# Wider state products and scans in the first block of a selective state space stage, with a quarter of the products on GpSimd

**Profile.** The page is one execution under the profiler, slowest core; times in us unless marked ns, Lnnn a source line. Parts: engine busy times, 40 slices in busy tenths (PEclk is TensorE's granted clock), DMA queues, the critical chain, the costliest instruction groups (busy, mean ns, idle before and its releaser), DMA issues. The chain is left out here.

```text
span 2147.7 us, 34463 instructions
## 1 busy us (share of the span) xinstructions
PE 1451.7 (68%) x12500; PEld 800.3 (37%) x12500; DVE 1375.1 (64%) x2434; ACT 937.0 (44%) x1728; POOL 750.4 (35%) x804
## 2 busy tenths in 40 slices
PE   5589933335776399138888349444549879879999
PEld 3344412223554343015555223200114434434666
DVE  1166677774334667837777774399899889889110
ACT  1255422222111153225555334333339868868454
POOL 0033300000000533034343100066568688688543
PEclk8655566666888599559999669755659989989999
DMA  1255300001000054165554223579856546534000
GB/s 69 88 197 207 145 20 0 0 0 44 0 0 2 38 177 146 43 128 83 99 92 83 38 70 90 131 176 229 210 148 147 128 98 159 126 89 109 1 11 11
DMA packets 147472, 194.81 MB, mean 91 GB/s; under 512 B 106527, under 2 KB 111583, under 8 KB 134272
## 3 DMA queue, kind: packets, MB, share of 16 engines
q1 hardware_dynamic: 147332, 192.92, 35.5%
HBM read 146.46 MB, written 23.36 MB: 79 GB/s over the span
## 5 line engine op out<-in xcount | busy, mean ns | idle before, releaser
L2438 POOL TENSOR_TENSOR mf_st<-mf_st,mf_c_rep 128x1024 f32<-128x1024 f32 x128 | 301.3, 2354 | 335.5 <-DVE mf_st L2512 335.5
L2512 DVE TENSOR_TENSOR_SCAN mf_st<-mf_dA,mf_u_ps 128x512 f32<-128x512 f32 x256 | 310.5, 1213 | 0.0
L2340 PE MATMUL mf_y_ps<-mf_st,c_consts 128*32 128x512 f32 x512 | 157.0, 803 | 169.8 <-POOL mf_st L2438 124.0
L2623 ACT ACTIVATE mf_dA<-c_dt,c_neg_a 128x496 f32<-128x496 f32 x256 | 167.1, 701 | 108.1 <-DVE mf_st L2512 107.6
L2382 PE MATMUL mf_eh<-mf_parts,mf_w 128*128 128x512 f16 x768 | 198.5, 397 | 18.9 <-POOL mf_parts L2461 9.6
L2402 PE MATMUL mf_ey<-mf_w,mf_hid 128*128 128x256 f16 x1536 | 192.8, 277 | 0.0
L2506 DVE TENSOR_TENSOR mf_u_ps<-mf_st,mf_b_ps 128x512 f32<-128x512 f32 x256 | 177.8, 695 | 17.8 <-DMA mf_st<-xs 6.5
L2465 POOL TENSOR_TENSOR mf_hid<-mf_g,mf_hid 128x512 f16<-128x512 f32 x128 | 148.2, 1158 | 101.2 <-ACT mf_g L2640 101.1
L2402 PEld LDWEIGHTS mf_ey<-mf_w,mf_hid 128*128 128x128 f16 x1536 | 152.6, 100 | 50.0 <-issue 6.3
L1058 POOL TENSOR_SCALAR mg_we<-mg_we 128x2048 f32<-128x2048 f32 x2 | 10.8, 5384 | 431.8 <-DMA mg_we<-in_l_we 431.8
L2637 ACT ACTIVATE mf_hid<-mf_eh,c_vecs 128x512 f16<-128x512 f32 x128 | 87.9, 687 | 112.3 <-PE mf_eh L2382 111.8
(11 more groups left out here) (470 smaller groups left out, 2894.2 us busy)
## 6 DMA issues: line engine op xcount, KB each, us to landing
mf_st<-xs SPq DMA_DIRECT2D x64, 1024.0 KB, 7.1
a_ctx_t<-in_ctx_t SPq DMA_DIRECT2D x16, 1024.0 KB, 6.6
a_ctx_n<-in_ctx_n SPq DMA_DIRECT2D x16, 1024.0 KB, 4.9
mo_raw<-in_l_w SPq DMA_DIRECT2D x16, 512.0 KB, 3.7
ws<-mo_split SPq DMA_DIRECT2D x32, 256.0 KB, 2.3
mf_w<-ws SPq DMA_DIRECT2D x32, 256.0 KB, 9.0
xs<-mi_xc SPq DMA_DIRECT2D x16, 256.0 KB, 4.2
zs<-mi_sz SPq DMA_DIRECT2D x4, 1024.0 KB, 6.8
```

Source lines behind the costliest of these rows:

```text
L2340: m = e.matmul(y_ps[T * j:T * j + T, :], c.pick[:, gg, :], st[u % RING][:, j, :], start=(gg == 0), stop=(gg == 3))
L2438: e.tensor_tensor(half(u, h), half(u, h), over(c_rep[u // UNITS % 2][:, :], [P, 2, BT], 1), ALU.mult).then_inc(hcs("done"), 1)
L2512: e.tensor_tensor_scan(st[u % RING][:, j, :], dA[:, n % AHEAD, :], u_ps[j % 2][:, :], 0.0, ALU.mult, ALU.add).then_inc(hs("done"), 1)
L2623: e.activation(by_batch(dA[:, n % AHEAD, :])[:, :, 1:], dt, ACT.Exp, scale=c.neg_a[:, at:at + 1]).then_inc(dAs("done"), 1)
```

**Timings so far.**

| what | us |
|---|---|
| time, median of 3 runs (2148.16 to 2151.17) | 2149.32 |
| the profiled execution: time / span | 2149.31 / 2147.7 |
| VectorE busy (share of the span) | 1375.1 (64%) |
| TensorE matmuls busy | 1451.7 (68%) |
| ScalarE busy | 937.0 (44%) |
| GpSimd busy | 750.4 (35%) |
| scans of the last stage (L2512), 256 of them | 310.5 |
| products with B (L2506), 256 | 177.8 |
| products with C (L2438), 128 | 301.3 |

**Computes.**

```python
def step(h, ts):                      # scanned over 32 times, for 64 sequences
    dt, B_t, C_t, x_t = ts
    dA = jnp.exp(A[None] * dt[:, :, None])
    dBx = dt[:, :, None] * B_t[:, None, :] * x_t[:, :, None]
    h = dA * h + dBx
    y = jnp.einsum('bdn,bn->bd', h, C_t) + D * x_t
    return (h, y)
...
y = y * jax.nn.silu(z)
y = y @ out_proj_w.T + out_proj_b
r = y + residual                      # then a layer norm
...
h = jax.nn.gelu(jnp.einsum('nd,edh->neh', xf, w1) + b1, approximate=False)
y = jnp.einsum('neh,ehd->ned', h, w2) + b2
out = (y * norm_g[:, None, None]).sum(axis=1)
```

**Modification.** In the first block the decay factors of half a unit (1024 columns) are written into PSUM, one half in the two banks `eh`, the other in `ey`. The product with B and the scan work on half a unit at a time and in place in `st`. Of every fourth unit (3, 7, 11, 15) GpSimd makes the whole product (2048 columns), two slots ahead, in front of that slot's first product with C; it first scales its own copy of B in `b_rep`. The fetch of the next block's B moves from slot 8 to slot 13 and waits for the last of these products. Blocks two to four keep the old form with renumbered counts. The helper `done(sem, k, n)` makes a counted semaphore.

```diff
@@ -2188,8 +2188,9 @@
         sb, ps, sem = tensors(nc, ctx, "mf")
         u_ps = [ps(f"u_ps{u}") for u in range(2)]
         b_ps, y_ps = ps("b_ps"), ps("y_ps")
-        eh = [ps(f"eh{u}") for u in range(2)]
-        ey = ps("ey", (P, 2 * BT))
+        eh2, ey = ps("eh", (P, 2 * BT)), ps("ey", (P, 2 * BT))
+        eh = [eh2[:, u * BT:(u + 1) * BT] for u in range(2)]
+        early = [eh2, ey]
         st = [sb(f"st{u}", [P, 4, BT]) for u in range(RING)]
         dA = sb("dA", [P, AHEAD, BT])
         b_rep = sb("b_rep", [P, BT])
@@ -2216,6 +2217,8 @@
         made = sem("made")
         us, hs, dAs, hcs, y_t, b_kept, skip, gated = (done(sem, k) for k in
                                                       ("us", "hs", "dAs", "hcs", "y_t", "b_kept", "skip", "gated"))
+        us0, hs0, dAs0 = (done(sem, k, n) for k, n in (("us0", 1), ("hs0", 1), ("dAs0", 2)))
+        pool_us, b_scaled = done(sem, "pool_us"), sem("b_scaled")
         outs, r1, my_var, my_std, my_normed, affine = (done(sem, k) for k in
                                                         ("outs", "r1", "my_var", "my_std", "my_normed", "affine"))
         fg_var, fg_std, fg_normed, turns, rounded, rests = (done(sem, k) for k in
@@ -2263,6 +2266,10 @@
         def rows(b):
             return slice(b * KT_, (b + 1) * KT_)
 
+        def pools(u):
+
+            return u % 4 == 3
+
         def half(u, h):
             return st[u % RING][:, 2 * h:2 * h + 2, :]
 
@@ -2275,6 +2282,8 @@
                     return c.d["ssm"][NS * k:NS * (k + 1), at].unsqueeze(1).broadcast_to([NS, 8, BT])
 
                 e.wait_ge(*b_kept.at("done", i - 1))
+                if i == 1:
+                    e.wait_ge(*pool_us.at("done", UNITS // 4 - 1))
                 e.dma_start(b_rep[:, :], rep(0)).then_inc(b_in, 16)
                 if i > 1:
                     e.wait_ge(*hcs.at("done", 2 * (i - 1) * UNITS - 1))
@@ -2315,7 +2324,7 @@
                     fetch_gate(s // 4)
                 if RING <= s + RING - 1 < N and s > 0:
                     fetch(s + RING - 1)
-                if s < N and s % UNITS == 8 and s // UNITS + 1 < BLOCKS:
+                if s < N and s % UNITS == 13 and s // UNITS + 1 < BLOCKS:
                     replicate(s // UNITS + 1)
                 if s == UNITS:
                     e.dma_start(r[:, :, :], c.d["xns"][0]).then_inc(r_in, 16)
@@ -2343,8 +2352,7 @@
 
             def project(b, kk):
                 e.wait_ge(*gated.at("done", b * DC + DC - 1))
-                if b:
-                    e.wait_ge(*freed("out", 2 * b + kk))
+                e.wait_ge(*(freed("out", 2 * b + kk) if b else hs0.at("done", 2 * UNITS - 1)))
                 e.wait_ge(w_loaded, 32)
                 for k in (2 * kk, 2 * kk + 1):
                     out = bank("out", 2 * b + kk)[:, (k % 2) * C:(k % 2 + 1) * C]
@@ -2385,7 +2393,7 @@
 
             def bias(b):
                 e.wait_ge(made, 1)
-                e.wait_ge(*added.at("done", b * KT_ - 1))
+                e.wait_ge(*(added.at("done", b * KT_ - 1) if b else hs0.at("done", 2 * UNITS - 1)))
                 for h in range(2):
                     e.matmul(ey[:, h * BT:(h + 1) * BT].rearrange("p (k f) -> p k f", k=2), scale[:, :],
                              over(c.sm["b2"][0:E, :], [E, 2, C], 1), start=True, stop=False)
@@ -2434,9 +2442,19 @@
             def weigh(u, h):
                 if u % UNITS == 0 and h == 0:
                     e.wait_ge(c_in[u // UNITS % 2], (u // UNITS // 2 + 1) * 16)
-                e.wait_ge(*hs.at("done", 4 * u + 2 * h + 1))
+                e.wait_ge(*(hs.at("done", 4 * (u - UNITS) + 2 * h + 1) if u >= UNITS else hs0.at("done", 2 * u + h)))
                 e.tensor_tensor(half(u, h), half(u, h), over(c_rep[u // UNITS % 2][:, :], [P, 2, BT], 1),
                                 ALU.mult).then_inc(hcs("done"), 1)
+
+            def scale_b():
+                e.wait_ge(*b_kept.at("done", 0))
+                e.tensor_tensor(b_rep[:, :], b_rep[:, :], c.dt[:, 0:BT], ALU.mult).then_inc(b_scaled, 1)
+                e.wait_ge(b_scaled, 1)
+
+            def enter(u):
+                e.wait_ge(x_in[u % RING], (u // RING + 1) * 16)
+                e.tensor_tensor(st[u % RING][:, :, :], st[u % RING][:, :, :], over(b_rep[:, :], [P, 4, BT], 1),
+                                ALU.mult).then_inc(pool_us("done"), 1)
 
             def gate(n):
                 q = n % DC
@@ -2464,11 +2482,14 @@
                 e.wait_ge(*gelus.at("done", n))
                 e.tensor_tensor(hid[n % HIDS][1][:, :], g[n % 2][:, :], hid[n % HIDS][0][:, :], ALU.subtract).then_inc(los("done"), 1)
 
-            for each in (hcs, gated, affine, rests, los):
+            for each in (hcs, gated, affine, rests, los, pool_us):
                 each.start(e)
+            scale_b()
             for s in range(SLOTS):
                 b, p = post(s)
                 steps = hiddens(s)
+                if s + 2 < UNITS and pools(s + 2):
+                    enter(s + 2)
                 if s < N:
                     weigh(s, 0)
                 if p == 2:
@@ -2493,20 +2514,33 @@
         def _(e):
             def keep_b(i):
                 e.wait_ge(b_in, (i + 1) * 16)
-                e.wait_ge(*us.at("done", 4 * UNITS * i - 1))
+                if i:
+                    e.wait_ge(*(us.at("done", 4 * UNITS * (i - 1) - 1) if i > 1 else us0.at("done", 2 * UNITS // 4 * 3 - 1)))
                 e.tensor_tensor(b_ps[:, :], b_rep[:, :], c.dt[:, i * BT:(i + 1) * BT], ALU.mult).then_inc(b_kept("done"), 1)
 
+            def enter_early(u, h):
+                if not pools(u):
+                    e.wait_ge(x_in[u % RING], (u // RING + 1) * 16)
+                    e.tensor_tensor(half(u, h), half(u, h), over(b_ps[:, :], [P, 2, BT], 1), ALU.mult).then_inc(us0("done"), 1)
+
+            def scan_early(u, h):
+                e.wait_ge(*(pool_us.at("done", u // 4) if pools(u) else us0.at("done", 2 * (u // 4 * 3 + u % 4) + h)))
+                e.wait_ge(*dAs0.at("done", 2 * u + h))
+                x = half(u, h).rearrange("p j t -> p (j t)")
+                e.tensor_tensor_scan(x, early[h][:, :], x, 0.0, ALU.mult, ALU.add).then_inc(hs0("done"), 1)
+
             def enter(u, j):
+                n = 4 * (u - UNITS) + j
                 if u % UNITS == 0 and j == 0:
                     keep_b(u // UNITS)
                     e.wait_ge(*b_kept.at("done", u // UNITS))
                 if j == 0:
                     e.wait_ge(x_in[u % RING], (u // RING + 1) * 16)
-                e.wait_ge(*hs.at("done", 4 * u + j - 2))
+                e.wait_ge(*hs.at("done", n - 2))
                 e.tensor_tensor(u_ps[j % 2][:, :], st[u % RING][:, j, :], b_ps[:, :], ALU.mult).then_inc(us("done"), 1)
 
             def scan(u, j):
-                n = 4 * u + j
+                n = 4 * (u - UNITS) + j
                 e.wait_ge(*us.at("done", n))
                 e.wait_ge(*dAs.at("done", n))
                 e.tensor_tensor_scan(st[u % RING][:, j, :], dA[:, n % AHEAD, :], u_ps[j % 2][:, :], 0.0, ALU.mult,
@@ -2579,15 +2613,28 @@
                     e.scalar_tensor_tensor(x, ey[:, k * C:(k + 1) * C], norm_g[:, k:k + 1], x, ALU.mult,
                                            ALU.add).then_inc(added("done"), 1)
 
-            for each in (us, hs, b_kept, skip, r1, my_var, my_normed, fg_var, fg_normed, lg_read, mean_sq, less, added):
+            for each in (us0, hs0, us, hs, b_kept, skip, r1, my_var, my_normed, fg_var, fg_normed, lg_read, mean_sq, less, added):
                 each.start(e)
             e.memset(scale[:, :], W_SCALE).then_inc(made, 1)
             e.memset(dA[:, :, 0:BT:T], 0.0).then_inc(made, 1)
-            enter(0, 0)
+            for u in range(2):
+                e.memset(early[u][:, 0:2 * BT:T], 0.0).then_inc(made, 1)
+            keep_b(0)
+            e.wait_ge(*b_kept.at("done", 0))
+            enter_early(0, 0)
             for s in range(SLOTS):
                 b, p = post(s)
                 for j in range(4):
-                    if s < N:
+                    if s < UNITS and j % 2 == 0:
+                        h = j // 2
+                        if h == 0:
+                            enter_early(s, 1)
+                        elif s + 1 < UNITS:
+                            enter_early(s + 1, 0)
+                        else:
+                            enter(UNITS, 0)
+                        scan_early(s, h)
+                    if UNITS <= s < N:
                         if 4 * s + j + 1 < 4 * N:
                             enter(*divmod(4 * s + j + 1, 4))
                         scan(s, j)
@@ -2614,12 +2661,24 @@
 
         @block.scalar
         def _(e):
+            def decays_early(u):
+                i, q, gg = place(u)
+                dt = by_batch(c.dt[:, 0:BT])[:, :, 1:]
+                for h in range(2):
+                    e.wait_ge(*hs0.at("done", 2 * u + h - 2))
+                    to = by_batch(early[h][:, :])
```

(18 more changed lines are left out.)

**Outcome.** New time over old: 1.0054, so slower.

The kernel became slower: 2160.65 us (median of 5 runs, 2156.08 to 2163.86) against 2148.16 us (2144.39 to 2151.17), a ratio of 1.0054 with an interval of 1.0037 to 1.007. The profiled execution took 2163.86 us, its span is 2162.1 us.

A forecast was written before the change was run, and what follows sets the result against it. VectorE was taken to set the first block's pace, with 17 us to gain there; the refetch loop through GpSimd was to limit this to a net 7 us, carried to the end: 2142 us, range 2132 to 2150.

The forecast's parts named there:

- The durations of the wide operations: First block, VectorE: 1.2 us for a product and 2.3 us for a scan of 1024 columns.
- The loop product, weighing, sum, refetch: First block, GpSimd and fetch: product 4.7, three weighed units 14.1, sum 1.9, landing; 31.2 or 27.7 us per four units.
- the landing: Fetch in the first block's loop: median 10.5 us, or 7 us where no weights are being loaded.
- The sum: GpSimd's step in the first block's loop between weighing and refetch, put at 1.9 us.
- VectorE runs ahead of GpSimd into the second block: End of the first block: VectorE gets ahead of GpSimd and stays so into block two; no separate size given.
- Carried to the end: Behind the first block: the net gain of 7 us lasts to the kernel's end.
- The other side: First block: weight loads and bunched fetches stretch landing to 14 us, loop to 35, kernel near 2155; slower by over 0.2%: 0.14.
- the 17 us hoped for on VectorE: First block, VectorE alone: 25.6 against 29.9 us for four units, 4.3 us x 4 = 17 us, not all expected.

**Why the prediction was wrong.**

The main cause of the 12.5 us is one instruction's place: GpSimd's product for a unit stands ahead of the weighing of older units, and waits there for a fetch (35.8 us over the block), while that weighing is what frees buffers for the next fetches. With only the order exchanged, so that the product comes behind the weighing, the kernel took 2147.55 us, the time of before (2147.73 us), instead of 2160.65 us. The fetches landed no sooner in that kernel (14.4 and 17.2 us in the last two turns); but GpSimd weighed meanwhile, and its four products waited 9.0 us.

- **The durations of the wide operations: right.** I estimated 1.2 and 2.3 us; they took 1.20 and 2.28 us. With all products on VectorE the block was 4.3 us shorter than before in its one profile, though the times (ratio 1.0006, 0.9986 to 1.0025) don't resolve it.
- **The loop product, weighing, sum, refetch: the mechanism was right.** I named this loop as the limit: GpSimd's product of one unit, its weighing of three units, the sum over the states, the refetch of the freed buffer. Its turns (from one product of GpSimd to the next, four units later) can be read off GpSimd's timeline.
- **The size of one term was wrong: the landing.** I took 7 us for a fetch of x while no expert weights are loaded and 10.5 us while they are. From that I expected two of the groups of four units to gain 2 to 4 us each, and the last about nothing. Those medians come from a kernel that issues a fetch each 7.5 us. In the changed kernel the fetches come in bunches, three within about 9 us with the product's own fetch last, and it landed after 13.7, 15.3 and 17.0 us (issues at 1426.74, 1461.13 and 1497.13, products at 1440.43, 1476.44 and 1514.08). The turns were 33.2, 36.0 and 37.6 us against 29.9 us for four units: 106.8 against 89.8 us. I wrote that bunched fetches won't land sooner, but summed as if they landed no later. The three landings make 46.0 us; at 10.5 us each, the longer of my two figures, they would make 31.5. The weights are not the main part of it: with these loaded after the block the three landings were still 13.8, 14.3 and 13.0 us, the turns were 34.1 to 35.0 us, and the kernel took 2156.42 us. That the bunch itself makes the rest is not shown, since no run spread the fetches out.
- **One term was left out:** a gate product of 1.2 us that GpSimd also makes in two of these three turns. The sum, which I put at 1.9 us, took 1.1 up to the fetch's issue.
- **"VectorE runs ahead of GpSimd into the second block": wrong.** It waited 15.3 us for GpSimd's products and 14.2 us for fetches, beside the wait for the stage's first fetch that it had before, too. Shorter stretches at the block's two ends gave back 5.9 us of the 17.0, which leaves the 11.1 us by which the block grew.
- **Carried to the end: right.** Behind the block the two kernels need 633.7 and 633.2 us.
- **The other side was named, with too small a chance.** I gave a landing of 14 us, a loop of 35 us and 2155 us as the way to a slower kernel. That is what came: turns of 33.2 to 37.6 us and 2160.65 us. The price I put on it was low even by its own loop: three turns of 35 us are 15 us more than three of 29.9, and I charged 6.

The later fetch of the next block's B, which I did not count, makes the end of the block 3.5 us longer (14.3 against 10.8 us from GpSimd's last product to the first scan of block two); but with it early again the whole block was only 1.3 us shorter in its profile, and the kernel took 2163.85 us, no less than with the change.

**What to carry to other kernels.**

Before giving an idle engine a piece of work, ask what it waits for and what stands behind it in that engine's queue: if what stands behind frees the buffer that the piece waits for in its next turn, a loop is closed, and idle time turns into a wait. Add up such a loop with the landing that a bunch of fetches will have (13.7 to 17.0 us here), not with the median of an even stream (7.2 and 10.5 us). Here the cure was to put the product behind the weighing in GpSimd's order. It took the loss away and brought no gain: VectorE still waited 14.9 us for GpSimd's products, and of the 17 us hoped for on VectorE nothing could be measured.

**What the runs showed of the hardware.**

In these profiles a product of two SBUF operands on VectorE waited for GpSimd's running instruction. The multiplication of B by dt (512 columns) took 0.70 us where GpSimd had nothing to do, and 1.22 us in the kernel before, 2.23 us with all products on VectorE. In the timelines of these two kernels it ends 0.56 us behind the end of GpSimd's weighing:

```profile
1509.14 2.35 POOL L2438 TENSOR_TENSOR mf_st<-mf_st,mf_c_rep 128x1024 f32<-128x1024 f32 x1 [1.36 <-DVE mf_st L2512]
1510.83 1.22 DVE L2497 TENSOR_TENSOR mf_b_ps<-mf_b_rep,c_dt 128x512 f32<-128x512 f32 x1
```

```profile
1512.47 2.35 POOL L2444 TENSOR_TENSOR mf_st<-mf_st,mf_c_rep 128x1024 f32<-128x1024 f32 x1 [0.95 <-DVE mf_st L2527]
1513.15 2.23 DVE L2516 TENSOR_TENSOR mf_b_ps<-mf_b_rep,c_dt 128x512 f32<-128x512 f32 x1 [0.76 <-DMA mf_b_rep<-ssm]
```

The first fence is the kernel before (1511.49, then 1512.05), the second the one with all products on VectorE (1514.82, then 1515.38). The wide products and scans, which read one operand from PSUM, kept their 1.20 and 2.28 us beside the same weighing. In the changed kernel with only the next block's B fetched at slot 8 again, the multiplication started 0.02 us ahead of GpSimd's gate product (1519.81 and 1519.83): it took 0.68 us, and the gate product 1.77 us instead of 1.27. The Trainium skill, page "Trainium Architecture — The Big Picture", section "What this means for kernel authors", says that VectorE and GpSimd share one pair of ports to SBUF under an exclusive lock; the two ends 0.56 us behind GpSimd's agree with that.
